# First phase of a vision tower with selective scan and routed experts: pixels, embedding, roots, C columns and first decays put in other places

## The diff under test

Strip by strip, twelve transfers of pixels go into a buffer of their own, for the first strip ahead of bias and position embedding. ScalarE takes the pixels of one patch column at a time out of it. Strip 0 alternates between two sets of banks, with its weight products behind the embedding; later strips embed in slots 1 to 6 and not 5 to 10, and most later pieces of the front move three or four slots forward. The reciprocal roots of the three normalizations are taken by GpSimd with a power and not by ScalarE's Ln and Exp. The C columns come from a copy of the C part with a mask by GpSimd and six matmuls, not from 32 matmuls of the projected input. The low part of the log decay goes from GpSimd to VectorE. The first eight decays of strips 1 and 2 are made in slots 22 and 23 of the strip before, in three banks. Filler matmuls behind the last strip are left out.

```diff
...
+        x_in = sb("x_in", [TP, NCH, PATCH * IMG // 2])
+        x_p = sb("x_p", [TP, FLAT])
+        c_wide = x_p[:].rearrange("p (g b n) -> p g b n", g=WP, b=8)
+        combt = x_p[0:NE, :].rearrange("p (g n) -> p g n", g=WP)
+        work = sb("work", [TP, 4, WP, D])
+        ex, lg, w1, dl = (work[:, i] for i in range(4))
+        lo = w1
...
+        def banks(q, g):
+
+            if q == 0:
+                return (MA, MB, 2) if g % 2 == 0 else (0, 1, 3)
+            return (MA, MB, MB)
+
+        def decays(q, k):
+
+            pair = PAIRS * q + k // 4 + 1
+            if k < HS - 4:
+                return [(pair, k % 4 * 2), (pair, k % 4 * 2 + 1)]
+            if k >= HS - 2 and q + 1 < Q:
+                return [(pair, 4 * (k - HS + 2) + i) for i in range(4)]
+            return []
+
+        def decay_bank(pair, c):
+
+            return (LN, MA, MB)[c % 3] if pair % PAIRS == 0 else LN
...
+            def images(q):
+
+                if q > 0:
+                    sp.wait_ge(s["x_split"], WP * q)
+                for j in range(NCH):
+                    for th in range(2):
+                        sp.dma_start(x_in[64 * th:64 * th + 64, j, :], strips[2 * q + th][j % 2][j // 2]).then_inc(s["x_loaded"], 16)
 
             sp.dma_start(w_in, t["L0_tok_W"].rearrange("(a p) f -> p a f", p=96)).then_inc(s["w_loaded"], 16)
-            image(0)
-            image(1)
-            load(b_in[:], t["L0_tok_b"].partition_broadcast(TP))
+            images(0)
+            sp.dma_start(b_in[:], t["L0_tok_b"].partition_broadcast(TP)).then_inc(s["pos_in"], 16)
...
-            def centre(q, which, r, spread, done, roots):
+            def centre(q, which, r, spread, done):
 
                 pool.wait_ge(s[spread], q + 1)
+                pool.tensor_scalar(rs[:, r], mv[:, which, :, 1], 1e-5, None, ALU.add).then_inc(s[done], 1)
                 pool.tensor_scalar(nb[:, which], mv[:, which, :, 0], -1.0, None, ALU.mult).then_inc(s[done], 1)
-                pool.wait_ge(s[roots], 2 * q + 2)
-                pool.wait_ge(s[done], 2 * q + 1)
+                pool.wait_ge(s[done], 4 * q + 2)
+                pool.tensor_tensor(rs[:, r], rs[:, r], power[:], ALU.pow).then_inc(s[done], 1)
...
+                if i == 14:
+                    if q == 0:
+                        pool.wait_ge(s["set_dve"], 3)
+                    pool.wait_ge(s["rl"], 3 * (q + 1))
+                    pool.wait_ge(s["patch_t"], WP * (q + 1))
+                    wide = [TP, WP, 8, NST]
+                    pool.tensor_tensor(c_wide, bc[:, :, NST:2 * NST].unsqueeze(2).to_broadcast(wide),
+                                       mask_r[:].unsqueeze(1).unsqueeze(3).to_broadcast(wide), ALU.mult).then_inc(s["c_wide"], 1)
...
+                if i == 18:
                     pool.wait_ge(s["dl"], q + 1)
                     pool.tensor_tensor(ex, dl, rms[:].unsqueeze(1).to_broadcast([TP, WP, D]), ALU.mult).then_inc(s["dlr"], 1)
-                if i == 22:
-                    pool.wait_ge(s["hi"], q + 1)
-                    if q > 0:
-                        pool.wait_ge(s["l_in0"], 64 * q)
-                        pool.wait_ge(s["l_in1"], 64 * q)
-                    pool.tensor_tensor(lo[:].bitcast(F32R), lg, hi, ALU.subtract).then_inc(s["lo"], 1)
+                    pool.wait_ge(s["ss"], q + 1)
+                    pool.tensor_scalar(ss[:], ss[:], HALF * HALF / D, HALF * HALF * 1e-6, ALU.mult, ALU.add).then_inc(s["rsd"], 1)
+                    pool.wait_ge(s["rsd"], 2 * q + 1)
+                    pool.tensor_tensor(rs[:, 1], ss[:], power[:], ALU.pow).then_inc(s["rsd"], 1)
+                if i == 21:
...
+            def split(q, g):
+
+                if g == 0:
+                    act.wait_ge(s["x_loaded"], 32 * NCH * (q + 1))
+                    if q > 0:
+                        act.wait_ge(s["ccol_pe"], q)
+                else:
+                    act.wait_ge(s["patch_t"], q * WP + g)
+                act.activation(x_p[:].rearrange("p (n v) -> p n v", v=PATCH),
+                               x_in[:].rearrange("p j (n w) -> p (j n) w", w=IMG)[:, :, PATCH * g:PATCH * g + PATCH], ACT.Copy).then_inc(s["x_split"], 1)
+
+            def patch_out(q, g):
+
+                act.wait_ge(s["patch_t"], q * WP + g + 1)
+                if q > 0 and g < 2:
+                    act.wait_ge(s["l_in0"], 64 * q)
+                    act.wait_ge(s["l_in1"], 64 * q)
+                if q > 0 or g >= 2:
+                    act.wait_ge(s["emb"], q * WP + g - 1)
+                a, b, _ = banks(q, g)
+                act.activation(xt[:, g % 2, 0:512], ps[:, a, :], ACT.Copy).then_inc(s["patch_c"], 1)
+                act.activation(xt[:, g % 2, 512:FLAT], ps[:, b, 0:256], ACT.Copy).then_inc(s["patch_c"], 1)
+
+            def weights_out():
+
+                act.wait_ge(s["weights_pe"], 1)
+                act.activation(wdt_t[:], ps[0:RANK, LN, 0:D], ACT.Copy).then_inc(s["weights_act"], 1)
+                act.wait_ge(s["weights_pe"], 3)
+                act.activation(w_all[:, 0, 0:D], ps[:, 0, 0:D], ACT.Copy)
+                act.activation(w_all[0:64, 1, 0:D], ps[0:64, 1, 0:D], ACT.Copy).then_inc(s["weights_act"], 1)
...
                     last.then_inc(s["ss"], 1)
-                    act.wait_ge(s["ss"], q + 1)
-                    act.activation(lnv[:, 1], ss[:], ACT.Ln, scale=1.0 / D, bias=cols[:, 2:3]).then_inc(s["rsd"], 1)
-                    act.wait_ge(s["rsd"], 2 * q + 1)
-                    act.activation(rs[:, 1], lnv[:, 1], ACT.Exp, scale=-0.5, bias=cols[:, 5:6]).then_inc(s["rsd"], 1)
+                if i == 19:
...
+            for g in range(WP + 1):
+                if g < WP:
+                    split(0, g)
+                if g > 0:
+                    patch_out(0, g - 1)
             for i in range(HS):
+                if i == 9:
+                    weights_out()
                 front(0, i)
             for c in range(8):
                 decay(0, c)
             for q in range(Q):
                 for k in range(HS):
-                    pair, c = PAIRS * q + k // 4 + 1, k % 4 * 2
-                    if k < HS - 4:
+                    if q + 1 < Q and 1 <= k <= WP:
+                        patch_out(q + 1, k - 1)
+                    for pair, c in decays(q, k):
                         decay(pair, c)
-                        decay(pair, c + 1)
...
+                a, b, _ = banks(q, g)
                 for j in range(NCH):
-                    if j == 4 and g > 0:
+                    if j == 4 and q > 0 and g > 0:
                         pe.wait_ge(s["h"], q * WP + g)
-                    last = pe.transpose(ps[:, (MA, MB)[j // 4], j % 4 * 128:j % 4 * 128 + 128], x_p[:, g, 128 * j:128 * j + 128], ident[:])
+                    last = pe.transpose(ps[:, (a, b)[j // 4], j % 4 * 128:j % 4 * 128 + 128], x_p[:, 128 * j:128 * j + 128], ident[:])
                 last.then_inc(s["patch_t"], 1)
 
             def embed(q, g):
 
                 pe.wait_ge(s["patch_c"], 2 * (q * WP + g + 1))
+                if q == 0:
+                    if g < 2:
+                        pe.wait_ge(s["set_act"], NCH)
+                    else:
+                        pe.wait_ge(s["h"], g - 1)
                 for j in range(NCH):
-                    last = pe.matmul(ps[:, MB, 0:D], xt[:, g % 2, j * 128:(j + 1) * 128], w_t[:, j, :], start=(j == 0), stop=(j == NCH - 1),
-                                     skip_group_check=True)
+                    last = pe.matmul(ps[:, banks(q, g)[2], 0:D], xt[:, g % 2, j * 128:(j + 1) * 128], w_t[:, j, :], start=(j == 0),
+                                     stop=(j == NCH - 1), skip_group_check=True)
                 last.then_inc(s["emb"], 1)
...
-                if i == 18:
+                if i == 15:
                     pe.wait_ge(s["rl"], 3 * q + 2)
-                    for kc, p in ((0, 128), (1, 64)):
-                        for b in range(8):
-                            last = pe.matmul(ps[:, MA, 0:96], w_c[0:p, kc, b, :],
-                                             xnt[0:p, kc].rearrange("p g (r b) -> p g r b", b=8)[:, :, :, b],
-                                             start=(kc == 0 and b == 0), stop=(kc == 1 and b == 7), skip_group_check=True)
+                    pe.wait_ge(s["c_wide"], q + 1)
+                    for g in range(WP):
+                        last = pe.matmul(ps[:, MA, 16 * g:16 * g + 16], c_wide[:, g].rearrange("p b n -> p (b n)"), sel_r[:], start=True, stop=True,
+                                         skip_group_check=True)
...
+                if pair % PAIRS == 0 and c > 2:
+                    pe.wait_ge(s["a"], n_ - 2)
+                elif n_ >= 1 and (pair % PAIRS > 0 or c == 0):
                     pe.wait_ge(s["a"], n_)
-                pe.matmul(ps[:, LN, 0:2 * D], sel[:, 2 * hh + j2, :], l_row[:, half, slot:slot + 2, :].rearrange("p t d -> p (t d)"),
+                if pair % PAIRS == 0 and c in (1, 2):
```

(99 more changed lines are left out.)

270 lines of the change are left out of this document (122 added, 148 removed).

## What the kernel has to compute

```python
def reference(x, ...):
    h = patchify(x) @ W.T + b + pos_emb                       # (64, 36, 192)
    h = h + attn(layernorm(h))
    return h + ffn(layernorm(h))

def attn(x):                                                  # per token of width 192, 16 states
    B_sel, C_sel = split(x @ W_bc)
    delta = softplus(x @ W_dt @ W_dtp + b_dt)
    delta = soft_clamp(delta * rsqrt(mean(delta**2) + 1e-6) * rms_scale)   # a tanh
    A_bar = (1 + 0.5 * delta * A) / (1 - 0.5 * delta * A)
    B_bar = sqrt(delta) * B_sel / (1 - 0.5 * delta * A)
    h_t = A_bar_t * h_{t-1} + B_bar_t * 0.5 * (x_t + x_{t-1})
    return sum(C_sel * h_t) + D_param * x
```

## Where the time went without the edit

| | before |
|---|---|
| time, median of 3 runs | 1098.72 us (1096.55 to 1098.8) |
| the profiled execution: time, span | 1108.32 us, 1106.3 us |
| TensorE busy | 881.3 us (80%) |
| VectorE busy | 312.3 us (28%) |
| ScalarE busy | 349.5 us (32%) |
| GpSimd busy | 374.5 us (34%) |
| first instruction of the second phase | 538.36 us |
| granted TensorE clock, 80 to 120 us | 0.59 |
| granted TensorE clock, 240 to 280 us | 0.70 |
| granted TensorE clock, 560 to 1106 us | 0.95 |

### Its profile

How to read it: one execution, slowest core, us unless ns; L and a number is a source line. 1 busy time by engine, 2 the same in 40 slices (tenths; PEclk the granted TensorE clock), 3 DMA queues, 4 the chain that set the end, 5 groups by cost and what they waited for, 6 DMA issues and landing times.

```text
span 1106.3 us, 18370 instructions
## 1 busy us (share of the span) xinstructions
PE 881.3 (80%) x5722; PEld 738.2 (67%) x5723; DVE 312.3 (28%) x919; ACT 349.5 (32%) x738; POOL 374.5 (34%) x320
## 2 busy tenths in 40 slices
PE   1561778857679737988778899989999999999994
PEld 1451455533456524655477899889999898898994
DVE  4111425344245527683561000000100000000100
ACT  2255424654435365422142122112222121221220
POOL 6024200522003231100033345344445444444553
PEclk9985689867798768987959999999999999999998
DMA  7301410005000050010602334883524666544324
GB/s 149 97 1 41 106 29 1 1 11 131 6 1 1 7 122 7 1 27 21 197 22 65 58 69 84 223 208 59 127 44 103 145 146 145 124 108 98 46 40 102
DMA packets 61104, 82.19 MB, mean 74 GB/s; under 512 B 8625, under 2 KB 46594, under 8 KB 61026
## 3 DMA queue, kind: packets, MB, share of 16 engines
q1 hardware_dynamic: 43202, 61.51, 20.9%
q0 software_dynamic: 17856, 20.07, 11.1%
HBM read 60.55 MB, written 14.86 MB: 68 GB/s over the span
## 4 chain that ended last, share of the span: by engine, by line
PE 21%; DMA 18%; issue 7%; DVE 3%; ACT 1%; DVEq 0%; POOLq 0%; POOL 0%; ACTq 0%
DMA acc_dram<-ys,ixs 14%; PE ps L1287 9%; PE ps L1280 5%; PE ps L1281 4%; DMA xg<-rows_dram,ixg 4%; PE ps L1258 1%; DVE same_blk L1150 1%; PE ps L1273 1%; DVE is_row L1383 1%; ACT is_blk L1206 1%; PE ps L1247 0%; PE ps L1274 0%; DVE ixs L1409 0%; POOL acc_dram L1178 0%; DVEq L1402 0%
## 5 line engine op out<-in xcount | busy, mean ns | idle before, releaser
L1178 POOL DMA_INDIRECT acc_dram<-ys,ixs x92 | 146.0, 1587 | 245.0 <-DVE ixg L1410 140.7
L1280 PE MATMUL ps<-xa,w1a 128*128 128x128 f32 x1104 | 216.9, 277 | 5.8 <-issue 4.5
L1287 PE MATMUL ps<-w,ht 128*128 128x192 f32 x1104 | 206.0, 338 | 10.7 <-issue 4.9
L1281 PE MATMUL ps<-xb,w1b 65*128 65x128 f32 x1104 | 213.5, 274 | 0.0
L1287 PEld LDWEIGHTS ps<-w,ht 128*128 128x128 f32 x1104 | 184.0, 196 | 20.3 <-issue 19.9
L1236 ACT ACTIVATE ht<-ps 128x768 f32<-128x768 f32 x92 | 74.5, 810 | 385.0 <-PE ps L1281 385.0
L1280 PEld LDWEIGHTS ps<-xa,w1a 128*128 128x128 f32 x1104 | 169.8, 191 | 12.9 <-issue 11.1
L1407 DVE TENSOR_SCALAR ys<-ps,xg 128x192 f32<-128x192 f32 x92 | 38.4, 418 | 461.3 <-PE ps L1287 253.3
L1281 PEld LDWEIGHTS ps<-xb,w1b 65*128 65x128 f32 x1104 | 167.4, 191 | 0.0
L533 ACT ACTIVATE a_t<-ps,cols 128x384 f32<-128x384 f32 x144 | 83.4, 579 | 193.6 <-PE ps L691 191.8
L691 PE MATMUL ps<-l_row,sel 96*128 96x384 f32 x144 | 75.1, 521 | 78.3 <-DMA l_row<-lo 43.1
(11 more groups left out here) (233 smaller groups left out, 860.0 us busy)
## 6 DMA issues: line engine op xcount, KB each, us to landing
w<-in_L_ffn_W SPq DMA_DIRECT2D x32, 576.0 KB
w1a<-in_L_ffn_W SPq DMA_DIRECT2D x32, 384.0 KB
x_in<-in_x SPq DMA_DIRECT2D x36, 192.0 KB, 3.5
w1b<-in_L_ffn_W SPq DMA_DIRECT2D x32, 192.0 KB
u_row<-ub SPq DMA_DIRECT2D x18, 156.0 KB, 3.4
rows_dram<-row SPq DMA_DIRECT2D x6, 336.0 KB, 3.7
h<-in_L_tok_pos_emb SPq DMA_DIRECT2D x6, 288.0 KB
l_row<-xt SPq DMA_DIRECT2D x12, 144.0 KB, 3.3
```

The lines of the kernel that those rows point to most:

```text
L1178: pool.indirect_dma_start(acc_dram, bass.IndirectOffsetOnAxis(ixs[:, j:j + 1], 0), ys[:, j, :], None, compute_op=ALU.add).then_inc(s["adde ...
L1280: pe.matmul(dst, w1a[:, k, c * 128:(c + 1) * 128], xa[:, x, :], start=True, stop=False)
L1281: last = pe.matmul(dst, w1b[:, k, c * 128:(c + 1) * 128], xb[:, x, :], start=False, stop=True)
L1287: last = pe.matmul(ps[:, b, 0:D], ht[:, x, c * BLK:(c + 1) * BLK], w2[:, k, c, :], start=(c == 0), stop=(c == MC - 1))
```

## A guess before measuring

The prediction summed only the first phase, a 72-slot scan up to 538 us: minus 22, 5, 28 and 8, 3 given back, so minus 60, less a little for waits. It gave 1,043 us, range 1,018 to 1,075.

## Measured

Run time went down by 7.9%.

The changed kernel took 1009.53 us (median of 3 runs, 1008.26 to 1017.38) against 1098.72: a ratio of 0.9214, with a 95% interval of 0.914 to 0.9288. The profiled execution took 1008.26 us, with a span of 1006.5.

A forecast was written before the change was run, and what follows sets the result against it.

The forecast's parts named there:

- The start: Before strip 0's scan: embedding ends near 41 us, minus 22; three banks for first decays, minus 5; weight products give back 3.
- The slots: Inside the scan: six matmuls for the C columns return 4 us in each of two strips; embedding still costs TensorE its time.
- The roots: At the strip boundaries: a table load of 1.28 us goes with each pair of roots, counted within 14 us per boundary.
- The boundaries: Between strips: earlier softplus sum, decays ahead and fewer table loads cut VectorE's 22.96 us stop; 14 us each, minus 28.
- The deduction for new waits: Across the first phase: steps that lie closer can wait for each other, so a little comes off the minus 60.
- The other side: Late rows stop the scan in slots 22 and 23, boundaries and columns give nothing, lower clock adds some 40 us: 1,115 us.

## Review

### Why the prediction was right in direction and too small

The forecast was 1,043 us with a range of 1,018 to 1,075; the time was 1,009.5. The sum of the gains, minus 60 before a small deduction, was too small by a third: the first phase of the kernel lost 93.3 us, from 538.4 to 445.1.

**The main cause of the measured outcome** is that each strip's preparation (its front) came sooner. Strip 0's runs alone, and its first slot came 26.5 us earlier. The others' runs in the slots of the strip ahead. From a strip's first slot to the next strip's softplus sum it took 112.2 and 121.8 us before and 77.0 and 95.2 after, 35.2 and 26.6 us less; from that sum to the next strip's first slot it took 32.1 and 35.8 us before and 30.7 and 30.8 after. By place, 26.5 us came off the start, 27.5 off the twelve slots that embed and 39.0 off the two boundaries (from a strip's last slot to the next one's first); the rest cancels out.

No single part carries this. Against the change's ratio of 0.9214 (0.914 to 0.9288), it was 0.9335 (0.9263 to 0.9407) with the roots back on ScalarE, so GpSimd's roots were worth 13 us (22 us in the one profiled execution), and 0.932 (0.9267 to 0.9374) with the embedding back behind the decays, 12 us. Both intervals overlap that of the change a little, so these sizes are rough. Against 0.9182 (0.9148 to 0.9217) with the first decays behind the boundary, it was 0.9335 (0.9268 to 0.9403) with one bank for them instead of three, 17 us, and 0.9283 (0.9254 to 0.9312) with all pieces two slots later, 11 us. The C columns alone, on the kernel before, gave 0.9946 (0.9906 to 0.9985), 6 us. The earlier pixels and the second set of banks at the start were not put back alone; what they gave is read from the two traces.

Point by point:

1. **The start** was forecast at minus 24: 22 for an embedding that begins and runs faster, 5 for three banks under the first decays, 3 given back by weight products that move behind the embedding. It measured minus 26.5. The embedding was done at 37.2 us instead of 63.7: its first patches were transposed at 16.95 us and not at 36.60, and from there it took 20.2 us and not 27.1. Of the strip's twelve transfers of pixels eight were issued only from 25.21 us on before the change; now all are issued by 8.85 us. From the first decay to the first slot it took 6.3 us and not 11.1, and what lies between the embedding and the first decay took 4.9 us more. So this step was right, with terms that were each 5 us off at most and partly offset each other.

2. **The slots** are the step that failed. The prediction took it that "the embedding still costs TensorE its time in the slots" and credited the slots with the C columns alone, 8 us. Strips 0 and 1 lost 19.1 and 10.2 us between their first and last slots. The six slots that embed took 48.0 and 50.8 us before and 36.6 and 34.7 after, 27.5 us less in all. A steady one went from 6.6 to 5.6 us, because it was never paced by TensorE's matmuls alone: TensorE waited 1.69 us for ScalarE's copies, which stood behind two decays, and waits 0.39 us now. With only that order put back, the slots returned to 6.6 us. That is some 12 us. The rest lies in a strip's first embedding slot, 12.4 and 17.3 us before and 8.4 and 6.5 after. In strip 1 before the change, ScalarE had there the two table loads of a root, copies of pixels and six rows of a normalization ahead of what TensorE needed. The first row is a steady slot, the others are that first one:

```profile
158.72 1.92 PEld L624 LDWEIGHTS ps<-w_t,xt 128*128 128x128 f32 x12 [1.69 <-ACT xt L475]
...
282.40 1.54 PE L617 MATMUL ps<-ident,x_p 128*128 128x128 f32 x6 [3.71 <-ACT x_p L463]
...
290.34 4.21 PE L624 MATMUL ps<-w_t,xt 128*128 128x192 f32 x12 [4.04 <-ACT xt L475]
```

TensorE waits 3.71 us for the pixels and 4.04 for the copies. The clock has a share as well: the same twelve matmuls take 4.21 us here and 2.22 in strip 1's first embedding slot after the change. No run put this slot back as a whole, so the share of each stays open. The C columns themselves were sized well: put into the kernel before alone, they took 4.6 and 2.7 us out of their two slots.

3. **The roots** were priced as one table load of 1.28 us for each. They took two: the first phase has 29 loads before the change, 13 after it, and 29 with the roots back on ScalarE. That run cost 13 us by the ratio. ScalarE works in order, so two loads and two short activations, 3.2 us, delayed what stood behind them. In slot 20 TensorE waited 4.41 us for a decay instead of 1.18, and VectorE 9.58 us for the clamp's result instead of 6.44, which is the 3.1 us that this slot grew. The start is the exception: with the roots on ScalarE it was 3.4 us shorter in that trace, 89.6 us against 93.0; GpSimd's power takes 1.36 us there, and what makes up the rest wasn't taken apart.

4. **The boundaries** were forecast at minus 14 each, for an earlier softplus sum, decays ahead of the boundary and the roots' loads, and measured minus 17.6 and minus 21.4. The reason given was half wrong. Decays ahead of the boundary did nothing that shows: with them behind it again the kernel took 1,012.5 us, a ratio of 0.9182 (0.9148 to 0.9217) against 0.9214 (0.914 to 0.9288). What the decays had to give was the number of banks, which the prediction counted at the start only: with the decays behind, one bank instead of three made both boundaries 6.0 to 6.5 us longer. The rest goes with the softplus sum's earlier slot: the 31 us from the sum to the next first slot are nearly as long as before, but six slots run under them, not three. With all pieces two slots later, and the decays behind, the boundaries grew by 3.9 us each and the time by 11 us, and a part of the 3.9 can be the clock's (0.50 granted there, 0.82 and 0.76 without the two slots).

5. **The deduction for new waits** was justified in kind. TensorE now waits 7.49 us inside slot 20, where VectorE's subtraction of the low part waits for ScalarE. Slot 20 took 3.1 and 4.1 us before and takes 9.7 and 8.7 now, so 11.2 of the boundaries' 39.0 us were moved into the strips and not won. Boundary and slot 20 together lost 27.8 us, close to the 28 forecast; that agreement is luck in part, since the decays gave nothing by their place and some 6 us at each boundary by their banks. The other slots of strips 0 and 1 then lost 40 us, five times the 8 credited to them.

6. **The other side**, late rows that hold the scan in slots 22 and 23, so that boundaries and columns give nothing, and a lower clock that costs the second phase 40 us, did not come. The scan is held in slot 20, but the boundaries gave more than forecast, and the second phase's granted clock was 0.94 before and 0.95 after.

The clock plays a part in strip 0's gain. That strip ran at a granted 0.93 after the change and 0.81 before, strip 1 at 0.85 in both. In the two runs with the first decays behind the boundary and nothing else moved, in three banks and in one, strip 0 took 105.0 and 105.2 us at 0.86, against 99.8 in the changed kernel's trace. So about 5 of its 19.1 us go with a clock of 0.93 and not 0.86, and the step from 0.81 to 0.86 may hold some more; strip 1's 10.2 us came without it. Moving all pieces back by the full three or four slots wasn't tried, so what the slots beyond two were worth stays open.

### What to carry to other kernels

When a chain of preparation runs beside a loop whose engines issue in order, measure the chain from its start to its end through the slots, and look at every slot for two engines that wait for each other in turn: a copy that stands behind unrelated work on one engine paces the matmuls on the other, and reordering frees that time without removing any work. Price work on an in-order engine by what stands behind it: 3.2 us of table loads and short activations lengthened slot 20 by 3.1 and 4.2 us, and an embedding slot by 4.7. Work moved ahead of a boundary gave nothing that shows here; a second and third bank for a serial chain of eight decays gave 6 us at each of three places.

### What the runs showed of the hardware

GpSimd's power over 128x6 elements took 1.36 us, where its multiplication of the same shape took 0.21; this shows at the start, where nothing else hides it:

```profile
39.39 1.36 POOL L394 TENSOR_TENSOR rs<-rs,power 128x6 f32<-128x6 f32 x1
40.83 0.21 POOL L396 TENSOR_TENSOR nb<-nb,rs 128x6 f32<-128x6 f32 x1
```

A table load took 1.28 us, and the activation behind it began 0.02 us after its end (180.80 + 1.28 = 182.08, then 182.10, in the run with the roots on ScalarE). The Trainium skill, "ScalarE: Activation LUTs", section "What ACT_TABLE_LOAD costs", gives about 1283 ns for the load, with which the trace agrees, and a drain that brings each switch to about 2.66 us in total; no such drain stands ahead of the load or behind it here (the instruction before it ended at 180.78), and the measurement decides.

In the changed kernel the clamp's Ln, a copy and Exp follow each other with one load ahead of them, as one table set with both functions is named in the code. The kernel before loaded a table of 1.28 us between the copy and Exp, its row at 245.06 us:

```profile
245.06 1.28 ACT L524 ACT_TABLE_LOAD   x1
```

The changed kernel:

```profile
183.73 1.25 ACT L559 ACTIVATE work<-work,cols 128x1152 f32<-128x1152 f32 x1
185.01 1.16 ACT L561 ACTIVATE xt<-work 128x1152 fp32r<-128x1152 f32 x1
186.08 1.24 ACT L562 ACTIVATE work<-work,cols 128x1152 f32<-128x1152 f32 x1
...
187.34 1.28 ACT L571 ACT_TABLE_LOAD   x1
```

The Trainium skill, "ScalarE activation tables: per-element evaluation and per-set limits", section "What a function is on this engine", says that two functions in one set need no switch; this trace agrees. The load is moved here and not saved: it stands ahead of the next decays now, where before the change none stood. The first phase has 29 loads before the change, 13 after it, and 29 again with the roots back on ScalarE and both sets still named: all 16 that went are the roots'.
